# Masking on GpSimd by an integer multiplication in 22 key tiles, instead of on TensorE by an added product

### What does this kernel compute?

```python
scores = jnp.einsum('bhqd,bhkd->bhqk', Q, K) / np.sqrt(D_K).astype(np.float32)
scores = jnp.where(mask == 0, -jnp.inf, scores)
attn = jax.nn.softmax(scores, axis=-1)
out = jnp.einsum('bhqk,bhkd->bhqd', attn, V)
```

### What was edited?

In 22 (unit, key tile) steps of the masked blocks (`CAPPED`: step 0 of every unit, and in blocks 6 and 7 also step 2 of the first three units) TensorE no longer adds the mask product. POOL instead multiplies the probabilities of each half step, taken as int32, by the mask (0 or 1), in place, after the exponential. The product with V of such a step is issued at half step 2s+5 instead of 2s+2, after that of the next step. Key tiles are walked from the last to the first. The copy of `pv` to `o_raw` moves by a half step where the unit's third step is capped, and the split of the maxima by one step where it would fall on a capped step. VectorE makes the integer-valued mask for two key tiles once.

```diff
--- before.py
+++ after.py
@@ -40,6 +40,22 @@
 NSM = 3
 NM = 3
 NP = 4
+
+
+CAP_TILES = {3: (0,), 5: (0,), NB - 2: (0, 2), NB - 1: (0, 2)}
+
+
+def is_capped(step):
+
+    k, j, kt = step // PER_BLOCK, step // KT % NJ, step % KT
+    return kt in CAP_TILES.get(k, ()) and (kt == 0 or j < NJ - 1)
+
+
+CAPPED = [step for step in range(STEPS) if is_capped(step)]
+CAP = {step: n for n, step in enumerate(CAPPED)}
+PV_AT = {2 * step + (5 if is_capped(step) else 2): step for step in range(STEPS)}
+PV_ORDER = [PV_AT[half] for half in sorted(PV_AT)]
+PV_PLACE = {step: n for n, step in enumerate(PV_ORDER)}
 
 
 def schedule():
@@ -137,7 +153,8 @@
             add(last, "down", k, 0)
             add(last + 0.5, "store", k, 0)
     for u in range(UNITS):
-        add(KT * (u + 1) - LEAD / 2, "split_max", u, 0)
+        step = KT * (u + 1) - LEAD // 2
+        add(step + (1 if step in CAP else 0), "split_max", u, 0)
         add(KT * (u + 1) - LEAD / 2 + 2.5, "max_t", u, 0)
     add(-14, "load_second", 0, 0)
     for n, step in enumerate((-1, -0.5, 1, 2, 4, 5)):
@@ -215,6 +232,7 @@
         vst = [sb(f"vst{i}", [128, KT, H, 32]) for i in range(SLOTS)]
         mask_max = sb("mask_max", [128, QT, SK])
         mask_exp = sb("mask_exp", [128, KT, 1, S], bf16)
+        mask_one = sb("mask_one", [128, KT, 1, S], i32)
         masked = sb("masked", [128, 2, SK], bf16)
         k_f = sb("k_f", [128, SK])
         k_rest = sb("k_rest", [128, SK])
@@ -293,6 +311,7 @@
 
         sm_filled, max_taken = sem("sm_filled"), sem("max_taken")
         st_filled, exp_done, pv_done, pv_emptied = (sem(n) for n in ("st_filled", "exp_done", "pv_done", "pv_emptied"))
+        capped = sem("capped")
         max_split = sem("max_split")
 
         filled = sem("filled")
@@ -512,7 +531,19 @@
                     flat = qst[slot][:, :, :].rearrange("p h c -> p (h c)").bitcast(f32)
                     nc.gpsimd.memset(flat[:, 1024 * (piece - 2):1024 * (piece - 2) + 1024], 0.0).then_inc(slot_set[slot], 1)
 
+            def cap(step, upper):
+
+                pool.wait_ge(exp_done, 2 * step + upper + 1)
+                if step == CAPPED[0] and upper == 0:
+                    pool.wait_ge(mask_set, 4)
+                heads = probs[step % NP][:, 2 * upper:2 * upper + 2, :]
+                nc.gpsimd.tensor_tensor(heads.bitcast(i32), heads.bitcast(i32), mask_one[:, KT - 1 - step % KT, :, :].broadcast_to([128, 2, S]), ALU.mult).then_inc(capped, 1)
+
             for half in range(FIRST, LAST + 1):
+                if half % 2 and half // 2 in CAP:
+                    cap(half // 2, 0)
+                if half % 2 == 0 and half // 2 - 1 in CAP:
+                    cap(half // 2 - 1, 1)
                 for task in TASKS.get(half, []):
                     kind, k, t = task
                     if kind == "split_k" and (k >= EXPANDED or t == 1):
@@ -576,11 +607,11 @@
                     layer, _b = BLOCKS[step // PER_BLOCK]
                     act.wait_ge(st_filled, half + 1)
                     if step >= NP and not odd:
-                        act.wait_ge(pv_done, step - NP + 1)
+                        act.wait_ge(pv_done, PV_PLACE[step - NP] + 1)
                     nc.scalar.activation(probs[step % NP][:, 2 * odd:2 * odd + 2, :], st[half % NST][:, :, :], ACT.Exp,
                                          scale=SCALES[layer]).then_inc(exp_done, 1)
-                if not odd and step > KT and step % KT == 1 and step // KT <= UNITS:
-                    u = step // KT - 1
+                u = (step - 1) // KT - 1
+                if step % KT == 1 and 0 <= u < UNITS and odd == (KT * u + 2 in CAP):
                     act.wait_ge(pv_done, KT * (u + 1))
                     if u >= NJ and u % NJ == 0:
                         act.wait_ge(filled, JOB[("out_t", u // NJ - 1, 1)] + 1)
@@ -774,6 +805,8 @@
                     elif kind == "mask":
                         dve.wait_ge(mask_in[1], 16)
                         nc.vector.tensor_scalar(mask_exp[:, :, 0, :], maskT_i[:, :, :], 0.0, MASK_EXP, ALU.is_equal, ALU.mult).then_inc(mask_set, 1)
+                        for i in (KT - 1, KT - 3):
+                            nc.vector.tensor_scalar(mask_one[:, i, 0, :], maskT_i[:, i, :], 0.0, None, ALU.not_equal).then_inc(mask_set, 1)
                     elif kind == "quant_w":
                         if t == 0:
                             dve.wait_ge(w_mean_set, 1)
@@ -884,20 +917,21 @@
 
                 step, odd = n // 2, n % 2
                 k, j, kt = step // PER_BLOCK, step // KT % NJ, step % KT
+                tile = KT - 1 - kt
                 layer, b = BLOCKS[k]
                 ks, qs, u = kst[k % SLOTS], qst[k % SLOTS], step // KT
                 if kt == 0 and not odd:
                     pe.wait_ge(max_placed[u % 2], 16 * (u // 2 + 1))
                 if n >= NST:
                     pe.wait_ge(exp_done, n - NST + 1)
-                if layer == 1:
-                    if n == 2 * PER_BLOCK * AT_BLOCK[(1, 0)]:
-                        pe.wait_ge(mask_set, 2)
-                    grouped(st[n % NST][:, :, :], id16[:, :], mask_exp[:, kt, :, :].broadcast_to([128, 2, S]), start=True, stop=False)
+                masks = layer == 1 and step not in CAP
+                if masks:
+                    pe.wait_ge(mask_set, 2)
+                    grouped(st[n % NST][:, :, :], id16[:, :], mask_exp[:, tile, :, :].broadcast_to([128, 2, S]), start=True, stop=False)
                 for g in range(2):
                     h = HG * j + 2 * odd + g
-                    ins = grouped(st[n % NST][:, g, :], ks[:, h % 8, 128 * kt:128 * kt + 128], qs[:, h, :],
-                                  start=layer == 0, stop=layer == 0 or g == 1)
+                    ins = grouped(st[n % NST][:, g, :], ks[:, h % 8, 128 * tile:128 * tile + 128], qs[:, h, :],
+                                  start=not masks, stop=not masks or g == 1)
                 ins.then_inc(st_filled, 1)
 
             def scores(u, n):
@@ -917,16 +951,20 @@
 
                 k, j, kt = step // PER_BLOCK, step // KT % NJ, step % KT
                 layer, b = BLOCKS[k]
-                if step % PER_BLOCK == 0:
+                place = PV_PLACE[step]
+                if place % PER_BLOCK == 0:
                     wait_emptied(pe, ("proj_v", k, 0))
                     wait_emptied(pe, ("proj_v", k, 1))
                 u = step // KT
-                if kt == 0 and u:
+                if place % KT == 0 and u:
                     pe.wait_ge(pv_emptied, u)
-                pe.wait_ge(exp_done, 2 * step + 2)
+                if step in CAP:
+                    pe.wait_ge(capped, 2 * CAP[step] + 2)
+                else:
+                    pe.wait_ge(exp_done, 2 * step + 2)
                 for g in range(HG):
-                    ins = nc.tensor.matmul(pv[32 * g:32 * g + 32, :], vst[k % SLOTS][:, kt, HG * j + g, :],
-                                           probs[step % NP][:, g, :], start=kt == 0, stop=kt == KT - 1)
+                    ins = nc.tensor.matmul(pv[32 * g:32 * g + 32, :], vst[k % SLOTS][:, KT - 1 - kt, HG * j + g, :],
+                                           probs[step % NP][:, g, :], start=place % KT == 0, stop=place % KT == KT - 1)
                 ins.then_inc(pv_done, 1)
 
             def job(task):
@@ -1036,8 +1074,8 @@
                 for task in TASKS.get(half, []):
                     if task in JOB:
                         job(task)
-                if half % 2 == 0 and 0 <= half // 2 - 1 < STEPS:
-                    weighted(half // 2 - 1)
+                if half in PV_AT:
+                    weighted(PV_AT[half])
 
 
 def kernel(**inputs):
```

### Where does the old version spend its time?

The page is one execution under the profiler, slowest core; times in us unless marked ns, Lnnn a source line. Parts: engine busy times, 40 slices in busy tenths (PEclk is TensorE's granted clock), DMA queues, the critical chain, the costliest instruction groups (busy, mean ns, idle before and its releaser), DMA issues.

```text
span 333.9 us, 14761 instructions
## 1 busy us (share of the span) xinstructions
PE 272.4 (82%) x6274; PEld 186.9 (56%) x6274; DVE 255.9 (77%) x683; ACT 218.1 (65%) x457; POOL 102.0 (31%) x220
## 2 busy tenths in 40 slices
PE   3229899889998989999888689999999689877432
PEld 1103367566665657797656366797776366544221
DVE  5218999999987887877797977878789986463773
ACT  3004398669787876867686756867667685795453
POOL 6837836005433942452150100453110100100100
PEclk9999799999999999999999979999999999999755
DMA  4625895600621473043307100043300000000000
GB/s 131 162 74 163 172 283 175 116 4 20 168 76 36 145 148 99 5 124 72 102 2 177 17 2 21 4 140 56 99 4 3 3 2 20 4 2 3 2 16 18
DMA packets 20375, 23.98 MB, mean 72 GB/s; under 512 B 2358, under 2 KB 17622, under 8 KB 19542
## 3 DMA queue, kind: packets, MB, share of 16 engines
q1 hardware_dynamic: 19484, 22.31, 25.9%
q10 hardware_dynamic: 826, 0.72, 0.8%
HBM read 13.44 MB, written 9.37 MB: 68 GB/s over the span
## 4 chain that ended last, share of the span: by engine, by line
PE 57%; DVE 17%; issue 7%; ACT 6%; POOL 5%; DMA 5%; ACTq 1%; SPq 0%; DVEq 0%; POOLq 0%
PE st L874 18%; PE pv L928 14%; PE sm L874 11%; PE side L874 10%; DVE masked L708 4%; DMA qst<-q_scratch 3%; DVE row_max L705 2%; ACT probs L580 2%; PE side L1017 2%; DVE y L836 1%; ACTq L356 1%; ACT o_raw L587 1%; DMA q_scratch<-q_parts 1%; DMA ctx_sb<-ctxT 1%; DVE y L843 1%
## 5 line engine op out<-in xcount | busy, mean ns | idle before, releaser
L580 ACT ACTIVATE probs<-st 128x512 f32<-128x512 f32 x256 | 149.0, 595 | 50.7 <-PE st L874 48.6
L874 PE MATMUL sm<-kst,qst 128*32 128x512 bf16 x1024 | 113.5, 392 | 19.6 <-DMA qst<-q_scratch 13.3
L874 PE MATMUL st<-qst,kst 128*32 128x256 bf16 x2048 | 113.0, 275 | 0.8 <-ACT probs L580 0.8
L708 DVE CUSTOM_DVE_ANT_0 masked<-sm,mask_max 128x512 bf16<-128x512 f32 x128 | 85.5, 686 | 21.0 <-PE sm L874 19.9
L705 DVE TENSOR_REDUCE row_max<-sm 128x1 f32<-128x512 f32 x128 | 82.2, 684 | 23.4 <-PE sm L874 21.8
L874 PEld LDWEIGHTS st<-qst,kst 128*32 128x32 bf16 x2048 | 69.7, 97 | 31.8 <-ACT probs L580 4.1
L928 PE MATMUL pv<-probs,vst 128*32 128x256 f32 x1024 | 84.1, 384 | 2.5 <-ACT o_raw L587 2.0
L874 PE MATMUL st<-mask_exp,id 128*32 128x512 bf16 x512 | 56.8, 380 | 1.8 <-ACT probs L580 1.8
L874 PEld LDWEIGHTS sm<-kst,qst 128*32 128x32 bf16 x1024 | 37.9, 98 | 28.3 <-DMA qst<-q_scratch 14.1
L928 PEld LDWEIGHTS pv<-probs,vst 128*32 128x32 f32 x1024 | 35.1, 110 | 13.9 <-ACT o_raw L587 6.6
L547 POOL CAST max_parts<-row_max 128x8 bf16<-128x8 f32 x32 | 6.5, 202 | 106.5 <-DVE row_max L708 81.9
(11 more groups left out here) (121 smaller groups left out, 344.7 us busy)
## 6 DMA issues: line engine op xcount, KB each, us to landing
kst<-k_scratch SPq DMA_DIRECT2D x14, 384.0 KB, 5.9
k_scratch<-k_parts SPq DMA_DIRECT2D x7, 384.0 KB, 2.9
qst<-q_scratch SPq DMA_DIRECT2D x14, 192.0 KB, 6.2
k_scratch<-k_parts SPq DMA_DIRECT2D x7, 256.0 KB, 2.9
q_scratch<-q_parts SPq DMA_DIRECT2D x7, 192.0 KB
k_scratch<-k_parts SPq DMA_DIRECT2D x10, 128.0 KB, 3.0
q_scratch<-q_parts SPq DMA_DIRECT2D x7, 128.0 KB
ctx_sb<-ctxT SPq DMA_DIRECT2D x2, 256.0 KB, 3.0
```

The costliest lines, as they stand in the source:

```text
L580: nc.scalar.activation(probs[step % NP][:, 2 * odd:2 * odd + 2, :], st[half % NST][:, :, :], ACT.Exp, scale=SCALES[layer]).then_inc(exp_do ...
L708: nc.vector.tensor_tensor_reduce(masked[:, n % 2, :], sm[count % NSM][:, :], mask_max[:, n // HG, :], 1.0, MASK_EXP, ALU.add, ALU.max, m_o ...
L874: ins = nc.tensor.matmul(out[c:c + 32], lhsT[:, c:c + 32], rhs, start=start, stop=stop)
```

### How fast was the old version?

| what | value |
|---|---|
| median of 3 runs | 334.96 us |
| profiled execution, time | 335.67 us |
| profiled execution, span | 333.9 us |
| TensorE busy (x matmuls) | 272.4 us, 82% (x6274) |
| VectorE busy | 255.9 us, 77% |
| ScalarE busy | 218.1 us, 65% |
| GpSimd (POOL) busy | 102.0 us, 31% |
| chain that ended last | PE 57%; DVE 17%; issue 7%; ACT 6%; POOL 5%; DMA 5% |
| the 512 mask matmuls (4 to a half step) | 56.8 us busy, 380 ns each |

### What was expected?

The prediction took TensorE to set the pace most of the time in the masked blocks. From 334.96 us it took off 5.1 and gave back 0.8, for 330.7 us, between 326.5 and 336.

### Did it help?

New time over old: 1.0845, so slower.

The changed kernel took 365.13 us (median of 4 runs, 362.17 to 366.16) beside 335.10 us for the kernel before (4 runs, 333.62 to 337.10): ratio 1.0845, 95% interval 1.0792 to 1.0897. It is slower by 30.0 us.

What follows compares the result with a forecast made beforehand.

Steps and rivals of the forecast that it cites:

- the 0.8 us given back for POOL: Masked blocks: multiplications stand in POOL's in-order queue ahead of row statistics and splits other engines wait for; costs 0.8 us.
- TensorE sets the pace, and 44 mask groups of about 0.215 us go: Masked blocks: TensorE leads most of the time; 22 key tiles lose 44 mask groups, 9.5 us of TensorE's work.
- The stretch named for the first masked block: First masked block: TensorE was said to be busy 32.83 of 35 us, VectorE 29.47, ScalarE 26.27.
- Of 9.5 us, 5.1 us are won: Masked blocks: 2.8 of 3.4 us where TensorE leads, 1.5 of 3.0 in the third, 0.8 of 3.0 in the last.
- One multiplication takes at most about 1.4 us and POOL has room for it: POOL, 44 multiplications of 128x512 words: 61 us in all; it idles 106.5 us ahead of the maxima's cast alone.
- The later product covers the multiplication: Capped tiles: the product with V comes three half steps later, about 3.3 us, which covers the second multiplication.
- The way to the other side that was named: POOL takes 5.6 us per tile; TensorE waits 22 us before late products, less 5 saved: about 352 us; slower, chance 0.15.

### Why was the prediction wrong?

The prediction was 330.7 us, between 326.5 and 336; measured were 365.13 us, 30.0 us above the kernel before. The step that failed is the 0.8 us given back for POOL: it stands for a cost of 32 us (365.13 against 333.10 us with both causes below away and the mask left out).

**The main cause of the loss: POOL's multiplications of 128x512 words make VectorE stand still.** While one runs (1.31 us), a VectorE instruction that copies or scales from SBUF to SBUF, or takes two inputs from SBUF, doesn't end before it: one on two elements per partition took 1.20 us instead of 0.17, and 24 such instructions add up to 19.9 us in the trace. With POOL occupied as long by powers on two elements, the mask left out of the 22 key tiles and all else as in the change, the kernel took 343.81 us instead of 365.13: 21.3 us are due to what the multiplication does besides holding POOL. With the split of the maxima put back as well, the same exchange was worth 18.5 us (351.18 to 332.72). TensorE waits for what comes out of the stretched instructions (8.9 us in all for the feed-forward's `back_diag`, 3.5 us before), and after one such gap it ran its next groups 0.42 us apart instead of 0.21, at the lower of its two clocks. The granted clock over the four masked blocks and what lies between them was 0.93 (205.8 us), with the powers 0.97 (185.5 us) and before 0.99 (177.2 us). By these the lower clock, half of the upper, lasted some 18 us longer than with the powers (0.07 of 205.8 us less 0.03 of 185.5 us, doubled), so at most some 9 us of the 21.3 went through the clock (an estimate).

That it is the stream of data, and not the integer multiplication as such, is seen in the kernel before, which has no integer multiplication on POOL. There an addition of 128x256 float32 did the same (timeline; the two VectorE instructions together last 1.00 us under it and 0.60 us where no such work of POOL runs):

```profile
114.68 0.73 POOL L568 TENSOR_TENSOR res<-res,rows_sb 128x256 f32<-128x256 f32 x1
114.75 1.00 DVE L743 TENSOR_SCALAR z<-z,moments,rstd 128x128 f32<-128x128 f32 x2 [1.09 <-POOL rstd L553]
...
145.80 0.60 DVE L743 TENSOR_SCALAR z<-z,moments,rstd 128x128 f32<-128x128 f32 x2
```

So the effect was to be seen in the trace that the prediction had.

**The second cause: the moved split of the maxima.** Put back alone at its old half step, ahead of the multiplications, it brought the changed kernel from 365.13 to 351.18 us. Moved by one step it stands behind the multiplications and, more to the point, behind the splits of keys or the norm's three instructions of the same half step; TensorE waited 11.1 us in all for the transposes of the split maxima, 1.2 us with the split put back. Even where the multiplications were cut to 128x2 words the move cost 4.9 us (338.04 against 333.10).

Point by point:

- "TensorE sets the pace, and 44 mask groups of about 0.215 us go": right. The stretch named for the first masked block, 110 to 145 us, begins some 13 us ahead of its first mask product; in the block itself TensorE's lead was larger, 34.79 us of 35 against 27.64 for VectorE. In a unit of the first masked block with one capped tile the time fell from 8.34 to 7.91 us, 0.43 us for two groups, once the two costs were away.
- "Of 9.5 us, 5.1 us are won": about right in size, and not where it was expected. With operations on two elements and the split put back the kernel took 333.10 beside 336.19 us; by the ratios the gain was 4.3 us (1.7 to 6.8) there and 4.1 us (3.0 to 5.2) with the powers. In one execution of each kernel the first two masked blocks were 2.5 us shorter (2.8 forecast), the last 1.1 us (0.8), and the third, of which 1.5 us were expected, not at all: 37.0 us against 36.9, with VectorE busy for 31.39 of 37.
- "One multiplication takes at most about 1.4 us and POOL has room for it": right in itself, 1.31 us, and POOL was 43% busy. With the split put back and the mask left out, holding POOL for 1.4 instead of 0.2 us a half step changed nothing (332.72 and 333.10 us).
- "The later product covers the multiplication": right. No wait of TensorE for a multiplication stands in the list of waits.
- "The multiplications stand ahead of row statistics and splits in POOL's queue, 0.8 us": this is the step that failed. It looked at POOL's instructions only as a queue and gave nothing to what they do to VectorE, which was worth 18.5 to 21.3 us; and it named the splits in the queue, but didn't follow the one that the diff itself moved back in it, worth 4.9 to 13.9 us.
- The way to the other side that was named, a multiplication of 2.8 us, didn't happen; the loss came by one way that the prediction didn't name and one that it had in its 0.8 us.

### What carries over to other kernels?

Idle time on GpSimd isn't free for work on large SBUF tiles: before moving work there, list VectorE's instructions of the same stretch that copy or scale from SBUF to SBUF or read two SBUF tiles, and expect each that meets it to last until GpSimd's instruction ends, however short it is, as 24 of 25 did here. Instructions of VectorE with an input from PSUM were spared (0 of 41). When a task is shifted in an in-order queue, look at what else is put into the queue at the new place: here one step was worth 14 us, because it put a 0.4 us split that TensorE was about to need behind some 5 us of work that was needed later.

### What did the runs show of the hardware?

- An integer multiplication on GpSimd of 128x512 words, in place, took 1.31 us, and 1.07 us where both inputs were the same tile and the output another; powers on 128x2 elements took 0.71 us.
- Under the multiplication all 18 TENSOR_SCALAR from SBUF to SBUF were stretched, even those of two elements; RECIPROCAL, TENSOR_REDUCE and the batch-norm instructions on SBUF (10 in all) and the 37 with an input from PSUM weren't, nor the four RECIPROCAL that read PSUM. Under the powers none of 30 TENSOR_SCALAR was, and under a float32 addition of 128x256 in the kernel before one was (0.74 us instead of 0.34). So what counted was the long instruction's stream of data, not that POOL was busy.
- Two short VectorE instructions in a row were caught by two multiplications in a row (1.20 and 1.18 us long, at 267.01 and 268.25 us): the wait isn't paid once, but anew with each multiplication.
